# First attention of a four-layer transformer block on Trainium2: queries of 12 of 16 head pairs as Strassen block products

## The chip, the cores and the metric

The kernel runs on one core of one Trainium2 chip. Its engines are TensorE (PE, with its weight loads PEld), VectorE (DVE), ScalarE (ACT), GpSimd (POOL) and SyncE (SP, which only issues DMAs here). Each executes its own instruction list in order and they meet through semaphores. The metric is the device time of one execution in microseconds (us).

## The reference, cut to what matters

Four layers, each adding to x (4 batches of 256 tokens, width 512): a cross attention with 32 heads over 4 key/value groups, a routed linear layer, a second cross attention, and a gated feed-forward layer. The change concerns the first:

```python
def _L0_xattn_ref(latents, context, Wq, Wk, Wv, Wo):   # latents = layernorm(x), (4, 256, 512)
    hidden_states = jnp.concatenate([context, latents], axis=1)          # 64 + 256 keys
    q = (latents @ Wq).reshape(b, q_len, 4, 8, 128)                       # 32 heads of 128
    k = (hidden_states @ Wk).reshape(b, kv_len, 4, 128)
    v = (hidden_states @ Wv).reshape(b, kv_len, 4, 128)
    scores = jnp.einsum('bqhgd,bkhd->bhgqk', q, k) * scale
    attn = jax.nn.softmax(scores, axis=-1)
    out = jnp.einsum('bhgqk,bkhd->bqhgd', attn, v).reshape(b, q_len, 4096)
    return out @ Wo
x = x + _L0_xattn_ref(_layernorm(x, axis=-1), ctx, L0_xattn_Wq, L0_xattn_Wk, L0_xattn_Wv, L0_xattn_Wo)
```

## The kernel before, in words

All matrix work is done in a split form: a float32 operand is held as a high part (rounded to fp32r) and a low part (what is left of it), and a product is three matmuls, high x high, low x high and high x low (`product`, lines 1765 to 1767; all such matmuls bear these lines, whatever they compute). So whatever feeds PE needs two instructions: one that rounds it (the high part) and one that subtracts (the low part).

The first attention is a software pipeline of 64 steps (`STEPS`): 16 pairs of heads (`p`) times 4 batches. In the code a step is t = 8i + k; `s = t - 2` is the step whose scores are computed. One step has four units (`u`): the two heads of the pair times two tiles of 128 queries. In step t each engine's list holds, unit by unit:

- PE: the scores of step s (3 matmuls of 320 keys), the three transposes of step s-1's normalised probabilities, in units 0 and 2 half of the query projection of step t (6 matmuls of 512 tokens each), in units 1 to 3 the attention-value products of step s-2 into bank `psO` (8 matmuls), and in units 1 and 3 the output products with Wo of step s-4 (6 matmuls each, bank `psW`).
- DVE: the row maximum of the unit (`negmax`, line 1371), the low part of the transposed probabilities (line 1394), the reciprocal of the row sums of the unit before (`rinv`, line 1402), and once in a step the low parts of the query (line 1380) and of psO (`o_lo`, line 1385), and two additions into the residual `xres` (line 1365).
- ACT: the high parts of all these, and the exponentials (line 982) with their row sums.
- POOL: the normalisation of the unit's probabilities, two instructions (lines 711 and 715), once `rinv` is there; and ahead of the units of a step the splits of weights: `split_wq` for one head of the next pair at the head of steps k%4 = 3 and k%4 = 0, `split_wo` for the pair's Wo at k%4 = 2.
- SP: the loads of the raw weights, once the split has freed their place, and between them the K and V loads of the next group.

The query projection of a pair gives 256 outputs (2 heads) for 1024 tokens, a 2 x 2 grid of 128 x 512 blocks; each block sums 4 chunks of 128 inputs, 12 matmuls, one block in each of the pair's four steps. The blocks go through the two banks `psQ`. The order on each engine is written out by hand, as in the code below; the first steps and the drain are unrolled (`known` is true there), the others are in hardware loops of 8 steps.

The last layer already uses block products: `combine` (lines 798 to 814) makes four weight sums of 256 columns on POOL, and DVE adds seven products up.

## Time and profile before

| what | value |
|---|---|
| median of 3 runs | 1370.27 us (1369.78 to 1371.28) |
| the profiled execution | 1367.06 us, of it 1365.3 us span from the first to the last instruction |
| PE / DVE / ACT / POOL busy | 1321.0 / 906.0 / 734.3 / 633.0 us |
| scores of the first attention | from 109 us to 755 us of the span |

Times in the views are microseconds from the first instruction of the span, unless marked ns. Matmuls are pipelined, so the duration of one overlaps the next; what a matmul costs is the distance between starts. The profile's views used here are the page (busy times), windows (a stretch and its length, then the busy us of PE, PEld, DVE, ACT and POOL, each with its count of instructions, then the mean granted clock of PE as a share of 2.4 GHz, the DMA share and GB/s), the timeline of one engine, and the list of waits.

### The profile page before, as it was taken

Reading aid. Unit: us, or ns where it says so; the run is one execution under the profiler, and the core shown is the slowest. Engines: PE = TensorE matmul, PEld = TensorE weight load, DVE = VectorE, ACT = ScalarE, POOL = GpSimd, SP = SyncE. Lnnn points to the kernel's source line nnn. Section 1 sums busy time; section 2 is a strip of 40 time slices with the busy share of each in tenths; the row PEclk is TensorE's granted clock in tenths of the full one; section 3 lists DMA queues with packets and bytes.
Section 4 is the critical chain, followed back from the end, with each engine's and each line's share of the span. In section 5 each row is a group of like instructions: output and inputs, shape, how many; then the busy total and the mean of one; then the engine's idle time right before and its main releaser. Section 6 shows DMA issues by size and latency. Waiting matters only on the chain. (4 is left out here: it accounts for less than half of the span.)

```text
span 1365.3 us, 24787 instructions
## 1 busy us (share of the span) xinstructions
PE 1321.0 (97%) x7320; PEld 1149.5 (84%) x7320; DVE 906.0 (66%) x1910; ACT 734.3 (54%) x1990; POOL 633.0 (46%) x944
## 2 busy tenths in 40 slices
PE   7989999999999999999999897999999998899999
PEld 6889888888888888888888687999999986688887
DVE  6436666666666666666666766777877777776675
ACT  6556545554554545455445334777777776644541
POOL 2204554445545445544454114866666522455442
PEclk9999999999999999999999999999999999999999
DMA  7783101211012101121000102322222110121101
GB/s 245 239 254 120 32 24 39 67 42 31 31 33 71 35 31 31 33 86 35 15 15 0 51 28 74 90 82 82 75 79 81 58 47 32 55 70 47 46 31 62
DMA packets 73277, 88.60 MB, mean 65 GB/s; under 512 B 14210, under 2 KB 44930, under 8 KB 73092
## 3 DMA queue, kind: packets, MB, share of 16 engines
q1 hardware_dynamic: 73220, 87.91, 20.5%
q8 instruction: 28, 0.46, 0.1%
q14 instruction: 29, 0.24, 0.1%
HBM read 71.10 MB, written 16.78 MB: 64 GB/s over the span
## 5 line engine op out<-in xcount | busy, mean ns | idle before, releaser
L1765 PE MATMUL bank<-arena 128*128 128x512 f32 (+2 forms) x1024 | 371.9, 363 | 6.3 <-issue 2.4
L1767 PE MATMUL bank<-arena 128*128 128x512 f32 (+2 forms) x1024 | 366.3, 358 | 0.0
L1766 PE MATMUL bank<-arena 128*128 128x512 f32 (+2 forms) x1024 | 365.5, 357 | 0.0
L1371 DVE TENSOR_REDUCE negmax<-bank 128x1 f32<-128x320 f32 x256 | 125.8, 491 | 215.4 <-PE bank L1767 215.4
L974 ACT ACTIVATE arena<-bank 128x384 fp32r<-128x384 f32 x256 | 126.1, 493 | 239.3 <-PE bank L1869 239.0
L1765 PEld LDWEIGHTS bank<-arena 128*128 128x128 f32 x1024 | 193.5, 189 | 44.3 <-issue 6.5
L711 POOL TENSOR_SCALAR prob<-prob,rinv 128x64 f32<-128x64 f32 x256 | 81.6, 319 | 321.0 <-DVE rinv L1402 321.0
L1766 PEld LDWEIGHTS bank<-arena 128*128 128x128 f32 x1024 | 193.7, 189 | 34.8
L1767 PEld LDWEIGHTS bank<-arena 128*128 128x128 f32 x1024 | 193.4, 189 | 26.3
L1765 PE MATMUL bank<-xnT_hi,arena 128*128 128x512 f32 x392 | 164.8, 420 | 6.0 <-DVE kv_val L1624 2.5
L1394 DVE TENSOR_TENSOR arena<-bank,arena 128x384 fp32r<-128x384 f32 x256 | 141.0, 551 | 23.9 <-ACT arena L974 23.9
L715 POOL TENSOR_SCALAR prob<-prob,rinv 128x320 f32<-128x320 f32 x256 | 136.6, 533 | 43.2 <-POOL prob L711 43.2
L1767 PE MATMUL bank<-xnT_lo,arena 128*128 128x512 f32 x392 | 154.7, 395 | 0.0
L1766 PE MATMUL bank<-xnT_hi,arena 128*128 128x512 f32 x392 | 154.6, 394 | 0.0
L982 ACT ACTIVATE prob<-bank,negmax 128x320 f32<-128x320 f32 x256 | 134.0, 523 | 3.7 <-DVE negmax L1371 3.6
L1869 PE MATMUL bank<-ident,prob 128*128 128x128 f32 x768 | 125.0, 271 | 0.0
L1765 PE MATMUL bank<-arena,xnT_hi 128*128 128x256 f32 (+1 forms) x384 | 114.6, 298 | 8.3 <-ACT kv_val L883 5.4
L1766 PE MATMUL bank<-arena,xnT_lo 128*128 128x256 f32 (+1 forms) x384 | 113.8, 296 | 0.0
L1767 PE MATMUL bank<-arena,xnT_hi 128*128 128x256 f32 (+1 forms) x384 | 113.8, 296 | 0.0
L1050 ACT ACTIVATE prob<-bank,negmax 128x64 f32<-128x64 f32 x256 | 76.5, 324 | 49.9 <-DVE negmax L1504 49.6
L1869 PEld LDWEIGHTS bank<-ident,prob 128*128 128x128 f32 x768 | 99.6, 141 | 1.8
L1064 ACT ACTIVATE arena<-bank 64x512 fp32r<-64x512 f32 x128 | 76.0, 594 | 29.8 <-PE bank L1767 27.5
(201 smaller groups left out, 2620.0 us busy)
## 6 DMA issues: line engine op xcount, KB each, us to landing
wo_raw<-wo SPq DMA_DIRECT2D x24, 512.0 KB, 3.5
wq_wide<-wq1T SPq DMA_DIRECT2D x32, 256.5 KB, 2.7
wq_wide<-wq SPq DMA_DIRECT2D x32, 256.0 KB, 2.7
vscr<-arena SPq DMA_DIRECT2D x24, 256.0 KB, 3.3
arena<-kscr SPq DMA_DIRECT2D x24, 256.0 KB, 3.4
kscr<-arena SPq DMA_DIRECT2D x8, 512.0 KB, 3.0
arena<-vscr SPq DMA_DIRECT2D x16, 256.0 KB, 3.2
...
```

The lines of the kernel that those rows point to most:

```text
L711: pool.tensor_scalar(prob[:, r, keys:keys + S2], prob[:, r, keys - S2:keys], rinv[:, r, 0:1], 1.0, ALU.mult, ALU.mult).then_inc(a.norm, 1)
L715: pool.tensor_scalar(prob[:, r, 0:keys], prob[:, r, 0:keys], rinv[:, r, 0:1], 1.0, ALU.mult, ALU.mult).then_inc(a.norm, 1)
L974: act.activation(PT[:, 0, (k - 3) % 2, 0:nkt, u * P:(u + 1) * P], psT[u % 2][:, 0:nkt * P].rearrange("p (t q) -> p t q", t=nkt), ACT.Copy) ...
L982: act.activation(prob[:, r, 0:keys], psS[u % 2][:, 0:keys], ACT.Exp, bias=negmax[:, r, 0:1], accum_out=rowsum[:, r, 0:1]).then_inc(a.exp, 1)
L1050: act.activation(prob1[:, r, to * S2:to * S2 + S2], psS[u][:, h * S2:h * S2 + S2], ACT.Exp, bias=negmax[:, r, h:h + 1], accum_out=rowsum[: ...
L1064: act.activation(vw_place(0, k, hh, half), vw_banks(s)[hh][S2 * half:S2 * half + S2, :], ACT.Copy).then_inc(a.vw_hi, 1)
L1371: dve.tensor_reduce(negmax[:, r, 0:1], psS[u % 2][:, 0:keys], AX, ALU.max, negate=True).then_inc(a.negmax, 1)
L1394: dve.tensor_tensor(PT[:, 1, (k - 3) % 2, 0:nkt, cols], psT[u % 2][:, 0:nkt * P].rearrange("p (t q) -> p t q", t=nkt), PT[:, 0, (k - 3) % ...
L1765: pe.matmul(dst, wT[0], mv_[0], start=first, stop=False)
L1766: pe.matmul(dst, wT[1], mv_[0], start=False, stop=False)
L1767: return pe.matmul(dst, wT[0], mv_[1], start=False, stop=last)
L1869: last = pe.transpose(psT[u % 2][:, kt * P:(kt + 1) * P], prob[:, r, kt * P:(kt + 1) * P], ident[:])
```

## The change

For pairs 4 to 15 (`BLOCKED = 4`) the 2 x 2 x 2 block structure of the projection (outputs halved by head, inputs halved, tokens halved) is computed by seven block products with 42 matmuls instead of eight with 48. Three things come with it.

Tokens: four sums of token blocks (T1 to T4) are made once, by DVE and ACT in steps 4 to 15, and put where nothing is needed any more (part of `xnT`, `cT`, `brow` and half of `O`, `stage1`). `O` therefore has one buffer, not two; the output product follows one step sooner (step s-3).

Weights: POOL makes four sums of 256 columns for each pair (`sum_weights`) and splits seven factors of 256 columns (`split_factor`), in small pieces behind the normalisations of units (`between`); Wo's split is cut into three such pieces.

Results: products 1 to 7 go through the two banks `psQ`; ACT copies the first, DVE adds seven times (`block_sums`), and the high and low parts of the four query blocks are made from SBUF.

Beside it: the load of the router weights moves into the attention, the bias rows take a way through DRAM, and the order of the unrolled steps is longer.

```diff
+factor = wq.rearrange("p z j c -> p z (j c)").rearrange("p z (s c) -> p z s c", s=4)
+wsum = [flat[:, CW * m:CW * m + CW] for m in range(4)]
+u_sum = [kv_val[:, n, :] for n in range(2)]
+c_sum = bb_bc[:]
+def products(p, n):
+    return 4 * BLOCKED + 7 * (p - BLOCKED) + n
...
 def load_wq(p, j):
-    wait(sp, a.wq_split[j], p)
+    if p <= BLOCKED:
+        wait(sp, a.wq_split[j], p)
+    else:
+        sp.wait_ge(a.factor, 7 * (p - 1 - BLOCKED) + (2, 5)[j])
     sp.dma_start(wq_raw[:, j, :], wq0[2 * p + j]).then_inc(a.wq_in[j], 16)
...
+sp.wait_ge(bias_lo, 1)
+sp.dma_start(biascr, bias_hl.bitcast(F32)).then_inc(bias_stored, 16)
...
+sp.wait_ge(a.t_lo, 8)
+sp.dma_start(rl_raw[:], rl).then_inc(rl_in, 16)
...
+def split_wo(p, par, part=None):
+    if part in (None, 0):
...
+    elif part == 1:
+        pool.wait_ge(a.wo_hi, p + 1)
+        pool.tensor_tensor(wo[:, 1, par, 0], wo_raw[:, 0], wo[:, 0, par, 0], ALU.subtract)
...
+def split_factor(p, n, slot, src, free):
+    m = 7 * (p - BLOCKED) + n
+    pool.wait_ge(a.q, free)
+    settled(pool)
+    pool.tensor_scalar(factor[:, 0, slot, :], src, 1.0, 1.0, ALU.mult, ALU.mult).then_inc(a.factor_hi, 1)
+    pool.wait_ge(a.factor_hi, m)
+    pool.tensor_tensor(factor[:, 1, slot, :], src, factor[:, 0, slot, :],
+                       ALU.subtract).then_inc(a.factor, 1)
+def sum_weights(p, part):
+    m = 4 * (p - BLOCKED)
+    a11, a12, a21, a22 = [wq_raw[:, j, CW * d:CW * d + CW] for j in range(2) for d in range(2)]
+    s1, s2, s3, s4 = wsum
+    if part == 0:
+        pool.wait_ge(a.wq_in[1], 16 * (p + 1))
+        if isinstance(p, int) and p == BLOCKED:
+            pool.wait_ge(a.wq_in[0], 16 * (p + 1))
+        wait(pool, a.factor, 7 * (p - BLOCKED))
+        pool.tensor_tensor(s1, a21, a22, ALU.add).then_inc(a.w_sum, 1)
+        pool.tensor_tensor(s3, a11, a21, ALU.subtract).then_inc(a.w_sum, 1)
+    else:
+        pool.wait_ge(a.w_sum, m + 1)
+        pool.tensor_tensor(s2, s1, a11, ALU.subtract).then_inc(a.w_sum, 1)
+        pool.wait_ge(a.w_sum, m + 3)
+        pool.tensor_tensor(s4, a12, s2, ALU.subtract).then_inc(a.w_sum, 1)
...
+if k % 4 == 3 and known and t + 1 < 4 * BLOCKED:
     split_wq(2 * i + (k + 1) // 4, 0)
-if k % 4 == 0 and not (isinstance(t, int) and t >= STEPS):
+if k % 4 == 0 and known and t < 4 * BLOCKED:
     split_wq(2 * i + k // 4, 1)
-if k % 4 == 2 and not (isinstance(t, int) and t >= STEPS):
+if k % 4 == 2 and not blocked:
     split_wo(2 * i + k // 4, (k // 4) % 2)
+def between(u):
+    if k % 4 == 2 and not (known and t >= STEPS):
+        p = 2 * i + k // 4
+        if u == 0:
+            split_wo(p, (k // 4) % 2, 0)
+        if u in (1, 2):
+            split_wo(p, (k // 4) % 2, u)
+        if u == 3 and not (known and t + 2 >= STEPS):
+            pool.wait_ge(a.wq_in[0], 16 * (p + 2))
+            split_factor(p + 1, 1, 0, a11, products(p + 1, -2))
+    if k % 4 == 3 and not (known and t + 1 >= STEPS):
+        p = 2 * i + (k + 1) // 4
+        begins = known and p == BLOCKED
+        if u < 2:
+            sum_weights(p, u)
+        if u == 2:
+            if begins:
+                split_factor(p, 1, 0, a11, 4 * BLOCKED - 1)
+            else:
+                split_factor(p, 2, 1, a12, products(p, -1))
+        if u == 3:
+            if begins:
+                split_factor(p, 2, 1, a12, 4 * BLOCKED - 1)
+            else:
+                split_factor(p, 3, 2, wsum[1], products(p, 0))
+    if k % 4 == 0 and not (known and t >= STEPS):
+        p = 2 * i + k // 4
+        if u == 0 and known and t == 4 * BLOCKED:
+            split_factor(p, 3, 2, wsum[1], 4 * BLOCKED)
+        if u == 0:
+            split_factor(p, 4, 3, wsum[2], products(p, 0))
+        if u == 2:
+            split_factor(p, 5, 0, a22, products(p, 1))
+    if k % 4 == 1 and not (known and t >= STEPS):
+        p = 2 * i + k // 4
+        if u == 0:
+            split_factor(p, 6, 1, wsum[0], products(p, 2))
+        if u == 2:
+            split_factor(p, 7, 2, wsum[3], products(p, 3))
...
+ for u in range(UNITS):
+    if live:
...
             pool.tensor_scalar(prob[:, r, 0:keys], prob[:, r, 0:keys], rinv[:, r, 0:1],
                                1.0, ALU.mult, ALU.mult).then_inc(a.norm, 1)
+    if blocked:
+        between(u)
...
+pool.wait_ge(a0.q, Q_DONE)
+pool.memset(brow[:].bitcast(F32), 0.0).then_inc(brow_zero, 1)
...
+blocked, p = (not known or 4 * BLOCKED <= t < STEPS), 2 * i + k // 4
+def query_hi(p_, n, j, half, src):
+    act.wait_ge(a.block_sum, 7 * (p_ - BLOCKED) + (1, 4, 5, 7)[n])
+    act.activation(Q[:, 0, j, 512 * half:512 * half + 512], src, ACT.Copy).then_inc(a.q_hi, 1)
 for u in range(UNITS):
-    if u == 3 and live(t):
+    if blocked and k % 4 == 0 and u == 0:
+        act.wait_ge(a.q, products(p, 1))
+        act.wait_ge(a.q_lo, 4 * p)
+        act.activation(u_sum[0], psQ[0][:], ACT.Copy).then_inc(a.p1, 1)
+    if blocked and k % 4 == 0 and u == 2:
+        query_hi(p, 0, 0, 0, c_sum)
+    if blocked and k % 4 == 1 and u == 3:
+        query_hi(p, 1, 1, 0, c_sum)
+    if blocked and k % 4 == 2 and u == 2:
+        query_hi(p, 2, 1, 1, u_sum[1])
+    if blocked and k % 4 == 3 and u == 0:
+        query_hi(p, 3, 0, 1, u_sum[0])
...
-wait(act, a.wo_sum, 2 * (s - 4))
-act.activation(O[:, 0, (k - 5) % 2, :], psO[:], ACT.Copy).then_inc(a.o_hi, 1)
+wait(act, a.wo_sum, 2 * (s - 3))
+act.activation(O[:, 0, 0, :], psO[:], ACT.Copy).then_inc(a.o_hi, 1)
...
+def query_lo(p_, n, j, half, src):
+    dve.wait_ge(a.q_hi, 4 * p_ + n + 1)
+    hi, lo = (Q[:, z, j, 512 * half:512 * half + 512] for z in range(2))
+    dve.tensor_tensor(lo, src, hi, ALU.subtract).then_inc(a.q_lo, 1)
+def block_sums(u):
+    if k % 4 == 0 and u == 1:
+        dve.wait_ge(a.q, products(p, 2))
+        dve.wait_ge(a.p1, p - BLOCKED + 1)
+        dve.wait_ge(a.q_lo, 4 * p)
+        dve.tensor_tensor(c_sum, psQ[1][:], u_sum[0], ALU.add).then_inc(a.block_sum, 1)
+    if k % 4 == 0 and u == 3:
+        query_lo(p, 0, 0, 0, c_sum)
+        dve.wait_ge(a.q, products(p, 3))
+        dve.wait_ge(a.block_sum, done + 1)
+        dve.tensor_tensor(u_sum[0], psQ[0][:], u_sum[0], ALU.add).then_inc(a.block_sum, 1)
+    if k % 4 == 1 and u == 1:
+        dve.wait_ge(a.q, products(p, 4))
+        dve.wait_ge(a.block_sum, done + 2)
+        dve.tensor_tensor(u_sum[1], psQ[1][:], u_sum[0], ALU.add).then_inc(a.block_sum, 1)
+    if k % 4 == 1 and u == 3:
+        dve.wait_ge(a.q, products(p, 5))
+        dve.wait_ge(a.block_sum, done + 3)
+        dve.wait_ge(a.q_lo, 4 * p + 1)
+        dve.tensor_tensor(c_sum, u_sum[1], psQ[0][:], ALU.subtract).then_inc(a.block_sum, 1)
+    if k % 4 == 2 and u == 0:
+        query_lo(p, 1, 1, 0, c_sum)
+    if k % 4 == 2 and u == 1:
+        dve.wait_ge(a.q, products(p, 6))
+        dve.wait_ge(a.block_sum, done + 4)
+        dve.tensor_tensor(u_sum[1], psQ[1][:], u_sum[1], ALU.add).then_inc(a.block_sum, 1)
+        dve.tensor_tensor(u_sum[0], psQ[1][:], u_sum[0], ALU.add).then_inc(a.block_sum, 1)
+    if k % 4 == 2 and u == 3:
+        query_lo(p, 2, 1, 1, u_sum[1])
+        dve.wait_ge(a.q, products(p, 7))
+        dve.wait_ge(a.block_sum, done + 6)
+        dve.tensor_tensor(u_sum[0], psQ[0][:], u_sum[0], ALU.add).then_inc(a.block_sum, 1)
+    if k % 4 == 3 and u == 1:
+        query_lo(p, 3, 0, 1, u_sum[0])
...
+def block_product(p, n, bank_, slot, tokens):
+    pe.wait_ge(a.factor, 7 * (p - BLOCKED) + n)
+    for d in range(2):
+        done = product(bank_[:], hl(factor, slot, slice(d * HD, (d + 1) * HD)),
+                       [t_[:, d] for t_ in tokens], d == 0, d == 1)
+    done.then_inc(a.q, 1)
+def block_products(u):
+    b11, b21 = (pair(xnT_hi, xnT_lo, slice(n, n + 2), first) for n in (0, 2))
+    b22 = pair(xnT_hi, xnT_lo, slice(2, 4), second)
+    p = 2 * i + (k + 1) // 4
+    done = 7 * (p - BLOCKED)
+    if k % 4 == 3 and u == 3 and not (known and t == STEPS - 1):
+        wait(pe, a.block_sum, done)
+        pe.wait_ge(a.q_lo, 4 * p - 1)
+        block_product(p, 1, psQ[0], 0, b11)
+    if k % 4 == 0 and u == 0:
+        pe.wait_ge(a.q_lo, 4 * p)
+        block_product(p, 2, psQ[1], 1, b21)
+    if k % 4 == 0 and u == 2:
+        pe.wait_ge(a.p1, p - BLOCKED + 1)
+        if known and p == BLOCKED:
+            pe.wait_ge(a.t_lo, 6)
+        block_product(p, 3, psQ[0], 2, T2)
+    if k % 4 == 1 and u == 0:
+        pe.wait_ge(a.block_sum, done + 1)
+        block_product(p, 4, psQ[1], 3, T3)
+    if k % 4 == 1 and u == 2:
+        pe.wait_ge(a.block_sum, done + 2)
+        block_product(p, 5, psQ[0], 0, T4)
+    if k % 4 == 2 and u == 0:
+        pe.wait_ge(a.block_sum, done + 3)
+        block_product(p, 6, psQ[1], 1, T1)
+    if k % 4 == 2 and u == 2:
+        pe.wait_ge(a.block_sum, done + 4)
+        block_product(p, 7, psQ[0], 2, b22)
...
+late = b >= 2 and not (known and s < 4 * BLOCKED)
+pe.wait_ge(a.q_lo, s - b + 4 if late else s - b % 2 + j + 1)
...
+if not known or 4 * BLOCKED - 1 <= t < STEPS:
+    block_products(u)
+if u % 2 == 0 and known and 0 <= t < 4 * BLOCKED:
...
+for t in range(2 * UNROLL):
+    step(t // UNROLL, t % UNROLL)
+pe.wait_ge(a.t_lo, 8)
...
-if u % 2 and live(s - 4):
+if u % 2 and live(s - 3):
-    w, tau = s - 4, u // 2
+    w, tau = s - 3, u // 2
```

## Rows read from the trace of the kernel before

**Rows 1.** page, busy us of each engine (share of span) and instructions

```profile
PE 1321.0 (97%) x7320; PEld 1149.5 (84%) x7320; DVE 906.0 (66%) x1910; ACT 734.3 (54%) x1990; POOL 633.0 (46%) x944
```

**Rows 2.** windows, busy us: PE, PEld, DVE, ACT, POOL, then PEclk, DMA share, GB/s

```profile
720.00:740.00 20.00, 20.00 (x110) 17.41 (x109) 12.56 (x31) 10.21 (x28) 9.97 (x18) 1.00 0.00 0
```

**Rows 3.** timeline of PE, steps 63 and 64 (start us, duration us)

```profile
730.40 0.30 PE L1765 MATMUL bank<-arena 128*128 128x320 f32 x1
...
731.08 0.48 PE L1765 MATMUL bank<-xnT_hi,arena 128*128 128x512 f32 x1
...
732.55 0.30 PE L1765 MATMUL bank<-arena 128*128 128x320 f32 x1
...
738.22 0.30 PE L1765 MATMUL bank<-arena 128*128 128x320 f32 x1
...
740.83 0.30 PE L1765 MATMUL bank<-arena 128*128 128x320 f32 x1
...
742.65 0.47 PE L1765 MATMUL bank<-arena 128*128 128x512 f32 x1
...
748.90 0.30 PE L1765 MATMUL bank<-arena 128*128 128x320 f32 x1
```

**Rows 4.** timeline of DVE in step 64

```profile
741.87 0.68 DVE L1385 TENSOR_TENSOR arena<-bank,arena 128x512 fp32r<-128x512 f32 x1
```

**Rows 5.** timeline of POOL, steps 63 and 64

```profile
734.84 0.32 POOL L711 TENSOR_SCALAR prob<-prob,rinv 128x64 f32<-128x64 f32 x1 [0.39 <-DVE rinv L1402]
...
740.64 0.32 POOL L711 TENSOR_SCALAR prob<-prob,rinv 128x64 f32<-128x64 f32 x1 [1.81 <-DVE rinv L1402]
...
743.85 0.32 POOL L711 TENSOR_SCALAR prob<-prob,rinv 128x64 f32<-128x64 f32 x1 [2.19 <-DVE rinv L1402]
...
744.84 0.32 POOL L711 TENSOR_SCALAR prob<-prob,rinv 128x64 f32<-128x64 f32 x1
```

**Rows 6.** timeline of POOL, splits of Wq and Wo in the first attention

```profile
317.46 0.62 POOL L682 TENSOR_SCALAR arena<-wq_wide 128x512 fp32r<-128x512 f32 x1
...
318.16 1.29 POOL L685 TENSOR_TENSOR arena<-wq_wide,arena 128x512 fp32r<-128x512 f32 x1
...
319.43 0.32 POOL L711 TENSOR_SCALAR prob<-prob,rinv 128x64 f32<-128x64 f32 x1
...
348.62 1.05 POOL L692 TENSOR_SCALAR arena<-wo_raw 128x1024 fp32r<-128x1024 f32 x1
...
349.75 2.41 POOL L694 TENSOR_TENSOR arena<-wo_raw,arena 128x1024 fp32r<-128x1024 f32 x1
```

**Rows 7.** timeline of POOL, weight sums in the last layer

```profile
1184.67 0.73 POOL L809 TENSOR_TENSOR prob<-prob 128x256 f32<-128x256 f32 x1
...
1185.37 0.74 POOL L810 TENSOR_TENSOR prob<-prob 128x256 f32<-128x256 f32 x1
...
1186.07 1.19 POOL L812 TENSOR_TENSOR prob<-prob 128x256 f32<-128x256 f32 x1
```

**Rows 8.** timeline of DVE beside these sums

```profile
1185.76 0.90 DVE L1619 TENSOR_TENSOR arena<-wo_raw,arena 128x512 fp32r<-128x512 f32 x1
```

**Rows 9.** timeline of PE, waits after the first attention, idle in brackets

```profile
765.82 0.47 PE L1765 MATMUL bank<-arena 128*128 128x512 f32 x1 [1.52 <-issue]
...
852.23 0.47 PE L1765 MATMUL bank<-arena 128*128 128x512 f32 x1 [1.89 <-DMA arena<-vscr]
```

**Rows 10.** windows of 2 us around these waits, columns as in rows 2

```profile
764.00:766.00 2.00, 0.48 (x3) 0.21 (x2) 0.97 (x2) 0.98 (x3) 0.00 (x0) 1.00 0.91 369
...
852.00:854.00 2.00, 1.77 (x6) 1.48 (x7) 0.68 (x2) 0.77 (x2) 1.92 (x3) 0.82 0.00 0
...
854.00:856.00 2.00, 2.00 (x11) 1.96 (x10) 1.91 (x4) 1.60 (x3) 1.92 (x2) 0.50 0.48 131
...
856.00:858.00 2.00, 2.00 (x16) 2.00 (x15) 1.10 (x2) 0.70 (x5) 2.00 (x4) 0.83 0.00 0
```

**Rows 11.** waits in the first attention: us in total, times, longest us

```profile
DVE negmax L1371 <- PE bank L1767: 209.0, 180, 1.4
```

More of the change, by code:

```diff
@@ L698, in step @@
                     s, ks = t - 2, (k - 2) % UNROLL
-                    live = not isinstance(t, int) or 0 <= s < STEPS
-                    if k % 4 == 3 and not (isinstance(t, int) and t + 1 >= STEPS):
+                    known = isinstance(t, int)
+                    live = not known or 0 <= s < STEPS
+                    blocked = not known or 4 * BLOCKED - 1 <= t < STEPS
+                    a11, a12, _, a22 = [wq_raw[:, j, CW * d:CW * d + CW] for j in range(2) for d in range(2)]
+                    if k % 4 == 3 and known and t + 1 < 4 * BLOCKED:
@@ L716, in step @@
                                                1.0, ALU.mult, ALU.mult).then_inc(a.norm, 1)
-                for t in range(-1, UNROLL - 1):
+                        if blocked:
+                            between(u)
+                for t in range(-1, 3 * UNROLL - 1):
                     step(t // UNROLL, t % UNROLL)
-                with pool.Fori(0, STEPS // UNROLL - 1) as i:
+                with pool.Fori(2, STEPS // UNROLL - 2) as i:
                     step(i, UNROLL - 1)
@@ L990, in attention @@
                     act.wait_ge(kv_stored[n], stored(NB, n))
-                act.wait_ge(const_in, 16 * 5)
+                act.wait_ge(const_in, 16 * 4)
                 act.activation(bias_hl[:, 0, :], bias_raw, ACT.Copy).then_inc(bias_hi, 1)
-                with act.Fori(1, STEPS // UNROLL) as i:
+                for t in range(UNROLL, 2 * UNROLL):
+                    step(1, t - UNROLL)
+                act.wait_ge(a.q, 4 * BLOCKED)
+                for d in range(2):
+                    act.activation(T1[0][:, d], t1_sum[d], ACT.Copy).then_inc(a.t_hi, 1)
+                act.wait_ge(a.t_lo, 6)
+                with act.Fori(2, STEPS // UNROLL) as i:
                     for k in range(UNROLL):
@@ L1006, in _ @@
             ln_hi(1, 0)
+            act.wait_ge(rl_in, 16)
             act.activation(rlw[:, 0, :], rl_raw[:], ACT.Copy).then_inc(f0_hi, 1)
@@ L1363, in add @@
                         wait(dve, a.wo_added, m)
-                        row = xres[:, TPB * (kw % 4) + tau, :]
-                        dve.tensor_tensor(row, wo_bank(m, known)[0][:], row, ALU.add).then_inc(a.wo_added, 1)
+                        row_ = xres[:, TPB * (kw % 4) + tau, :]
+                        dve.tensor_tensor(row_, wo_bank(m, known)[0][:], row_, ALU.add).then_inc(a.wo_added, 1)
+                    blocked, p = (not known or 4 * BLOCKED <= t < STEPS), 2 * i + k // 4
+                    done = 7 * (p - BLOCKED)
@@ L1367, in step @@
                     for u in range(UNITS):
                         r = (UNITS * (k - 2) + u) % RING
+                        if known and 4 <= t < 13:
+                            token_sums(u)
                         if live(s):
@@ L1374, in step @@
                                 block_out(LATE + 2 + s)
-                        if u == 3 and live(t):
+                        if blocked:
+                            block_sums(u)
+                        if u == 3 and known and 0 <= t < 4 * BLOCKED:
                             kq = k % UNROLL
```

164 lines of the change are left out of this document (119 added, 45 removed).

## The prediction, made before the result was known

> **What bounds the kernel now.** I read the page's busy times first [rows 1]: PE is busy 97% of the span, the others 46 to 66%. The windows say where this holds: in the first attention PE is busy 20.00 us of every 20, at full clock, while DVE has 12.56, ACT 10.21 and POOL 9.97 [rows 2]; this is one of 31 such rows from 120 to 740 us, and PE has 20.00 in each. So there each matmul that goes is worth its place in PE's order, but only as long as nobody makes PE wait. The timeline of PE shows what a place is worth, and it holds both kinds of step that I need [rows 3]. Step 63 is whole: 730.40 to 740.83, 10.43 us. Six query matmuls, half a step's projection, go from 731.08 to 732.55: 1.47 us. Step 64 has no query left to project: 740.83 to 748.90, 8.07 us. That is 2.36 us less, where two halves of 1.47 us would be 2.94: 0.58 us is not got back. The row at 742.65 shows most of why: unit 1's first attention-value matmul waits for psO, which DVE's o_lo frees at 741.87 + 0.68 = 742.55 [rows 4]. In a whole step unit 0's query half covers that.
>
> POOL's timeline is the other half of the argument. A normalisation (two instructions) takes 0.99 us when the next follows at once, 743.85 to 744.84 [rows 5]. Relative to the start of their step, units 0 and 2 are normalised from 4.44 us (734.84) and 10.24 us (740.64), and unit 3 only in the next step, 3.02 us in (743.85). These starts are set by DVE's reciprocals, which come one unit late; POOL waits for them, and what is put behind such a wait can't come earlier.
>
> **The change part by part.** *Matmuls.* A pair of heads goes from 48 to 42, for 12 pairs: 72 fewer. Where they go matters. Product 1 of a pair lies in unit 3 of the step before (k%4 = 3), the others in units 0 and 2 of steps 0, 1, 2, which so stay 10.43 us. Step 3 has no query work in units 0 and 2 and one product in unit 3: the short step plus one half, 8.07 + 1.47 = 9.54 us, 0.89 saved. There are 11 of these (steps 19 to 59): -9.8 us. Step 63 becomes a short step: -2.4. Step 15 has its old 12 matmuls and product 1: +1.5. If the 72 brought their whole 17.6 us, it would be 7.0 more than these -10.7; that is the o_lo wait, and nothing in the change removes it (ACT's o_hi already waited for the output products of the step before).
>
> *Pipeline one step shorter.* The output product follows one step sooner, so one step's twelve of them leave the drain, where PE is not full: between 0 and -2.9 us (2 x 1.47); I take -1.5.
>
> *Loads and bias rows.* SP's load of the next weights waits for factors 2 and 5 (step 0) instead of the splits (steps 3 and 0); the K and V loads of the next group stand behind them in SP's queue and are wanted two steps, some 20 us, later: 0. If a load came late, POOL would wait in its queue and PE behind it, as long as the load is late. The router weights move from the prologue into the attention, brow is zeroed by POOL after its last normalisation, and the bias rows go through DRAM with one load instead of four: nothing of it is wanted before the router stage. 0, or a little gained in the prologue.
>
> *DVE and ACT.* Per pair DVE gets seven sums of a 128x512 bank, at most 0.68 us each by the nearest row [rows 4], ACT one more copy. That is 4.8 us in 41.7, so DVE goes from 63% to some 74%. DVE waits for PE's scores 180 times in this stage, 209.0 us, 1.2 on average [rows 11]; each unit gets one such sum or, in unit 3 of steps 0 and 2, a sum behind the query's low part, which was there before. They fit into these waits: 0. In step 1 a query copy on ACT stands ahead of unit 3's exponentials and holds o_hi a little, but there unit 0's product covers it; where a short step has no such cover the o_lo wait is counted already. The token sums (steps 4 to 12) fall into the same waits of DVE: 0. If the cover failed, it is rival C.
>
> *POOL, the part that decides.* Before, a pair's query weights were split in two halves of 512 columns, two instructions and 1.97 us each (317.46 to 319.43) [rows 6]. Now there are seven factors of 256 columns, each one tensor_scalar and one tensor_tensor, and four sums. A tensor_tensor of 256 takes 0.70 us from start to start (1184.67 to 1185.37) [rows 7]. The tensor_scalar of 256 isn't in the trace: between 0.32 us (64 columns) and 0.62 us (512) [rows 5, 6], by the slope 0.40. With the 0.08 us hand-over a factor is 0.40 + 0.08 + 0.70 = 1.2 us (bounds 0.99, half of 1.97, and 1.4). Sums: 1.40 us for the first two, 1.48 for the two that depend on them. Wo's split (1.05 + 2.41 us [rows 6]) is cut in three in step 2; with the waits there it is through before unit 3's normalisation, so it delays nothing.
>
> Now follow POOL through a step 3, in us from that step's start. It can normalise unit 3 of step 2 from 3.02 on. Then, all in its one queue: that normalisation 0.99, factor 1 1.2, unit 0's normalisation 0.99, two sums 1.40, unit 1's 0.99, two sums 1.48, unit 2's 0.99, factor 2 1.2. Together 9.24, so factor 2 is there at 12.3. PE wants it for product 2 right after unit 0's scores and transposes of the next step: 9.54 + 0.68 (730.40 to 731.08) = 10.2. PE waits 2.0 us, with its whole queue behind it: scores, and so maxima and exponentials of unit 1. What is late next is nothing more: POOL catches up in steps 0 and 1, where only two factors a step are due, and meets the next pair's step 3 in the same state. So it recurs in each pair.
>
> One addition. The query's low part now subtracts two SBUF tensors on DVE; before, every subtraction and addition of this loop on DVE read a PSUM bank. In the last layer, POOL's sum at 1186.07 took 1.19 us instead of 0.74 beside a DVE subtraction with two SBUF inputs (1185.76) [rows 7, 8]. The fourth low part falls at about 3.2 us of step 3, into this chain: up to +0.45. I take 2.4 us a pair (bounds 1.6 with factors of 0.99, and 2.9 with both worst): 11 x 2.4 = +26.4. The Trainium skill, GPSIMD Engine Reference, section Key points, says that POOL shares its SBUF interfaces with VectorE and meets contention from instructions with two SBUF inputs; the trace agrees (1.19 against 0.74 us), and by it the 0.45 belongs in the chain; without it the sum would be up to 11 x 0.45 = 5 us less.
>
> *The first blocked pair* has no step ahead in which to prepare. Factor 1 stands behind unit 2's normalisation of step 15 (10.24 + 0.99 + 1.2 = 12.4); PE wants it at 7.82 + 0.68 = 8.5: 3.9 us. Factor 2 stands behind unit 3's (3.02 + 0.99 + 1.2 = 5.2 in step 16); wanted at 0.68: 4.5. Factor 3 stands behind unit 0's of step 16, which starts 2.29 us after unit 1's scores (732.55 to 734.84); PE has two units of 2.84 for 732.55 to 738.22, so 2.29 + 0.99 + 1.2 = 4.5 against 2.84 + 0.68 = 3.5: 1.0. Together +9.4.
>
> *Clock.* A waiting PE can lose its clock. After the idle 1.89 us before 852.23 the granted clock is 0.82, 0.50 and 0.83 in the next three stretches of 2 us (1.00 is 2.4 GHz, 0.50 is 1.2), a loss of 2 x (0.18 + 0.50 + 0.17) = 1.7 us; the idle 1.52 us before 765.82 left it at 1.00 [rows 9, 10]. My waits are 0.25 us shorter when counted as idle (the transposes' ends overlap): 2.15 us in eleven pairs, 3.6 and 4.2 in the first. So between 0 and 13 losses; the two long ones and about half of the others are likeliest, as 2.15 lies little above 1.89: 8 x 1.7 = +13.6. [...]
>
> **Sum.** -9.8 - 2.4 + 1.5 - 1.5 + 26.4 + 9.4 + 13.6 = +37.2. The profiled execution took 1367.06 us (span 1365.3 and 1.8 around it), 3.2 below the median 1370.27 of the three runs: 1404.3 for such an execution, 1407 for the median.
>
> **The rivals.**
> *The clock holds* (A). All as above without the 13.6: +23.6, 1394. For it: the 1.52 us row; against it: the 1.89 us row. Chance 0.30.
> *The clock is lost at every wait* (D). Thirteen times 1.7: +45.7, 1416. For it: each of my waits is above 1.89; against it: by little. Chance 0.14. [...]
> *POOL is in time* (B), the other side. If factor 2 is ready by 10.2, that is if the eight pieces take at most 7.2 us instead of 9.24, and the first pair's waits hide too, what is left is -9.8 - 2.4 + 1.5 - 1.5 = -12.2: 1358. With the first pair's 9.4 still paid it decides only below 0.25 us a pair (2.8 / 11). For it: POOL is idle half of the time. Against it: that idle time lies in steps 0 and 1, and four of the eight pieces are measured normalisations that can't shrink. Chance 0.11.
> *DVE becomes the bound* (C). If the sums delay each softmax by one of them, 0.6 us in 48 steps, +29 on top of A: 1423. Against it: the 1.2 us that DVE waits in a unit [rows 11]. Chance 0.05.
> *Losses and gains cancel*, within 0.2%: 0.02.
>
> **How the numbers follow.** The forecast, POOL's lateness with the clock lost in some pairs, has 0.38. No clock loss, factors of 0.99 and -2.9 in the drain give 1.5 - 9.8 - 2.4 - 2.9 + 17.6 + 9.4 = +13.4: 1384. Waits of 2.9, 13 losses and nothing from the drain give 1.5 - 9.8 - 2.4 + 31.9 + 9.4 + 22.1 = +52.7: 1423. The range 1384 to 1420 leaves out B, C and the edge of D. Faster by over 0.2% (2.7 us, about what measurement can tell): 0.11; within: 0.02; slower: 0.87.
>
> **What would show it.** In PE's timeline, once in four steps, about 2.4 us before a product's first matmul right after unit 0's transposes, ended by POOL's factor write; waits of about 4 us twice near step 15; a short step of 9.5 us ahead of each. In POOL's timeline, no gap from the first third of step 3 to factor 2. In the stretches of 2 us, clock below 1.00 in some of the stretches behind the waits. Steps 0 to 2 should otherwise stay 10.43 us. Wrong it would be if POOL showed waits in step 3 (then B), or PE waits in every step (then C).

## The result and the profile after

The changed kernel takes 1417.24 us (median of 4 runs, 1414.38 to 1418.70) against 1370.78 of the kernel before (median of 4): a ratio of 1.0336, 95% interval 1.0317 to 1.0356. That is slower, as forecast, by 46 us where 37 were forecast. The profiled execution took 1414.38 us, span 1412.4, 47.1 more than before's. Of the runs further down, three single executions that took 2426, 2851 and 5605 us are left out of all medians (the 1362.4 in experiment 9's expectation still counts one).

Its busy times, to be read beside [rows 1]:

```profile
PE 1320.1 (93%) x7248; PEld 1141.5 (81%) x7248; DVE 980.8 (69%) x2020; ACT 740.8 (52%) x2010; POOL 733.8 (52%) x1124
```

PE has 72 matmuls fewer, but is busy as long as before, 1320.1 us against 1321.0, as part of its work ran at a lower clock (below); it is 93% of a longer span. DVE, ACT and POOL got the 75, 7 and 101 us of the new sums and splits, and none is near full. Two neighbouring windows, columns as in [rows 2]:

```profile
600.00:620.00 20.00, 16.84 (x88) 14.04 (x87) 13.30 (x30) 9.71 (x26) 14.64 (x27) 1.00 0.22 70
620.00:640.00 20.00, 20.00 (x109) 17.34 (x108) 14.65 (x35) 9.50 (x27) 10.63 (x23) 1.00 0.20 62
```

A stretch that holds one pair's start has 16.84 us of PE, the next one all 20. So PE waits around the start of each pair, and the waits view says for whom (first attention; us in total, times, longest us):

```profile
DVE negmax L1627 <- PE bank L2029: 184.8, 148, 8.1
...
PE bank L2027 <- POOL arena L747: 34.6, 14, 4.6
...
PE bank L2027 <- DVE arena L1651: 6.0, 11, 0.5
PE bank L2027 <- issue: 3.9, 11, 0.4
```

34.6 us are waits for a factor that POOL writes at line 747: 11 regular ones, and three of the first pair. DVE still waits for PE 148 times [rows 11], so DVE is not the bound. Now PE's timeline through one step 3 and into the next step (step starts at 335.67 and 346.12), to be read beside [rows 3]:

```profile
335.67 0.30 PE L2027 MATMUL bank<-arena 128*128 128x320 f32 x1
...
337.15 0.38 PE L2027 MATMUL bank<-arena 128*128 128x320 f32 x1 [0.55 <-DVE arena L1651]
...
338.51 0.47 PE L2027 MATMUL bank<-arena 128*128 128x512 f32 x1 [0.36 <-issue]
...
342.83 0.48 PE L2027 MATMUL bank<-xnT_hi,arena 128*128 128x512 f32 x1
...
346.12 0.30 PE L2027 MATMUL bank<-arena 128*128 128x320 f32 x1
...
349.30 0.50 PE L2027 MATMUL bank<-xnT_hi,arena 128*128 128x512 f32 x1 [2.26 <-POOL arena L747]
```

Product 1 stands at 342.83, and product 2 waits 2.26 us at 349.30, ended by POOL's factor. The step is 10.45 us long, not 9.54, because of two more waits, 0.55 at 337.15 and 0.36 at 338.51. POOL in the same step, beside [rows 5 to 7]:

```profile
339.71 0.32 POOL L828 TENSOR_SCALAR prob<-prob,rinv 128x64 f32<-128x64 f32 x1 [0.21 <-DVE rinv L1659]
...
340.94 0.40 POOL L745 TENSOR_SCALAR arena<-wq_wide 128x256 fp32r<-128x256 f32 x1
341.42 0.74 POOL L747 TENSOR_TENSOR arena<-wq_wide,arena 128x256 fp32r<-128x256 f32 x1
...
343.12 0.76 POOL L760 TENSOR_TENSOR rl_out<-wq_wide 128x256 f32<-128x256 f32 x1
...
345.54 0.73 POOL L764 TENSOR_TENSOR rl_out<-rl_out,wq_wide 128x256 f32<-128x256 f32 x1
...
348.04 0.40 POOL L745 TENSOR_SCALAR arena<-wq_wide 128x256 fp32r<-128x256 f32 x1
348.53 0.72 POOL L747 TENSOR_TENSOR arena<-wq_wide,arena 128x256 fp32r<-128x256 f32 x1
349.23 0.32 POOL L828 TENSOR_SCALAR prob<-prob,rinv 128x64 f32<-128x64 f32 x1
```

From 339.71 on POOL has no gap but the 0.17 us between a normalisation's two instructions: unit 3's normalisation, factor 1 (340.94), unit 0's, two sums from 343.12, unit 1's, two sums from 345.54, unit 2's, factor 2 (348.04 to 349.25). A factor takes 0.40 + 0.08 + 0.72 = 1.2 us as estimated. The two unforeseen waits begin in step 2, where POOL's subtraction of half of Wo meets DVE's third query low part:

```profile
334.10 1.29 POOL L734 TENSOR_TENSOR arena<-wo_raw,arena 128x512 fp32r<-128x512 f32 x1
```

```profile
334.11 1.82 DVE L1532 TENSOR_TENSOR arena<-kv_val,arena 128x512 fp32r<-128x512 f32 x1
335.86 0.68 DVE L1566 TENSOR_TENSOR kv_val<-bank,kv_val 128x512 f32<-128x512 f32 x1
336.46 0.54 DVE L1651 TENSOR_TENSOR arena<-bank,arena 128x384 fp32r<-128x384 f32 x1
...
339.85 0.72 DVE L1532 TENSOR_TENSOR arena<-kv_val,arena 128x512 fp32r<-128x512 f32 x1
```

The same instruction takes 1.82 us at 334.11 and 0.72 at 339.85. Behind it in DVE's list stand the last block sum (335.86), whose result ACT copies ahead of o_hi, and the low part of unit 3 (336.46) that PE awaits at 337.15. 11 of the 12 third low parts took 1.82 us, the other low parts of the blocked pairs 0.68 to 0.72. In these 11 POOL's subtraction began 0.01 to 0.03 us ahead of DVE's and took 1.29 us. The 12th went the other way round: DVE's began 0.03 us ahead and kept its 0.68, POOL's took 1.81, and PE had neither of the two small waits in that pair.

```profile
378.41 1.81 POOL L734 TENSOR_TENSOR arena<-wo_raw,arena 128x512 fp32r<-128x512 f32 x1
```

```profile
378.38 0.68 DVE L1532 TENSOR_TENSOR arena<-kv_val,arena 128x512 fp32r<-128x512 f32 x1
```

The first pair:

```profile
246.65 0.77 PE L2027 MATMUL bank<-xnT_hi,arena 128*128 128x512 f32 x1 [4.60 <-POOL arena L747]
...
257.74 0.80 PE L2027 MATMUL bank<-xnT_hi,arena 128*128 128x512 f32 x1 [4.35 <-POOL arena L747]
...
265.73 0.50 PE L2027 MATMUL bank<-cT_hi,arena 128*128 128x512 f32 x1 [0.60 <-POOL arena L747]
```

4.60, 4.35 and 0.60 us. And the clock (the last three columns are granted clock, DMA share, GB/s), behind the wait that ended at 349.30 and around the one that ended at 481.05, 2.27 us long:

```profile
350.00:352.00 2.00, 2.00 (x13) 1.77 (x12) 0.55 (x2) 0.22 (x1) 1.35 (x3) 1.00 0.57 131
480.00:482.00 2.00, 0.95 (x2) 0.83 (x3) 0.71 (x3) 0.00 (x0) 1.75 (x5) 0.69 0.00 0
482.00:484.00 2.00, 2.00 (x6) 1.54 (x5) 0.00 (x0) 0.00 (x0) 1.09 (x2) 0.50 0.77 256
484.00:486.00 2.00, 2.00 (x12) 1.77 (x12) 1.39 (x3) 1.07 (x4) 0.00 (x0) 0.95 0.16 39
```

The first keeps full clock, the second falls to half. Only this one of the 11 regular waits did; each of the two long ones did too.

Where the 47.1 us went, from the starts of the same unit's transposes in both traces:

| stretch | forecast | measured |
|---|---|---|
| fill, steps 2 to 5 | 0 | +3.4 |
| step 15 and the first pair's waits | +10.9, with 2 lost clocks +14.3 | +16.4 |
| 11 regular pairs: waits / clock / short steps | +26.4 / +10.2 / -9.8 | +27.7 / +1.5 / -1.0 (in all +28.6) |
| step 63 | -2.4 | -1.4 |
| drain to the router's first matmul (781.76 before, 829.88 after) | -1.5 | +1.1 |
| behind it | 0 | -1.0 |
| sum | +37.2 | +47.1 |

In a regular pair the wait costs 2.52 us from start to start. Of the ten pairs from step 18 to step 58 eight took 44.2 to 44.3 us against 41.7 before, one 43.2 (without the two small waits) and one 45.7 (with the lost clock). In the first pair the 9.55 us of idle time are 10.1 from start to start, and 246.65 to 252 and 257.74 to 262 at half clock cost half their length, 4.8; with 1.5 for product 1 in step 15 that is the 16.4. The last two rows belong together: each kernel lost its clock once about here, the one after ahead of the router's first matmul (822 to 826), the one before behind it (781 to 785).

### The profile page after: what moved, and what is told of

It is laid out like the page before. It is cut to its first block and busy times, and to the rows that moved or that the text cites. A ratio compares the mean times of both kernels' runs of the same rounds, so it can differ in the third digit from the quotient of the medians.

```text
span 1412.4 us, 24858 instructions
## 1 busy us (share of the span) xinstructions
PE 1320.1 (93%) x7248; PEld 1141.5 (81%) x7248; DVE 980.8 (69%) x2020; ACT 740.8 (52%) x2010; POOL 733.8 (52%) x1124
## 5 line engine op out<-in xcount | busy, mean ns | idle before, releaser
L2027 PE MATMUL bank<-arena 128*128 128x512 f32 (+2 forms) x1048 | 386.1, 368 | 17.7 <-issue 6.6
L2029 PE MATMUL bank<-arena 128*128 128x512 f32 (+2 forms) x1072 | 386.1, 360 | 0.0
L2028 PE MATMUL bank<-arena 128*128 128x512 f32 (+2 forms) x1048 | 375.8, 359 | 0.0
L2027 PEld LDWEIGHTS bank<-arena 128*128 128x128 f32 x1048 | 198.9, 190 | 61.0 <-issue 21.5
L2028 PEld LDWEIGHTS bank<-arena 128*128 128x128 f32 x1048 | 199.2, 190 | 34.4
L2029 PEld LDWEIGHTS bank<-arena 128*128 128x128 f32 x1072 | 203.0, 189 | 28.7
L828 POOL TENSOR_SCALAR prob<-prob,rinv 128x64 f32<-128x64 f32 x256 | 88.0, 344 | 263.5 <-DVE rinv L1659 263.2
L832 POOL TENSOR_SCALAR prob<-prob,rinv 128x320 f32<-128x320 f32 x256 | 143.8, 562 | 42.5 <-POOL prob L828 42.1
L2027 PE MATMUL bank<-xnT_hi,arena 128*128 128x512 f32 x296 | 125.4, 424 | 40.0 <-POOL arena L747 34.0
L2029 PE MATMUL bank<-xnT_lo,arena 128*128 128x512 f32 x296 | 118.1, 399 | 0.0
L2028 PE MATMUL bank<-xnT_hi,arena 128*128 128x512 f32 x296 | 118.0, 399 | 0.0
L2027 PEld LDWEIGHTS bank<-xnT_hi,arena 128*128 128x128 f32 x296 | 56.8, 192 | 54.4 <-POOL arena L747 27.1
```

Of the source, the lines that this page charges most:

```text
L828: pool.tensor_scalar(prob[:, r, keys:keys + S2], prob[:, r, keys - S2:keys], rinv[:, r, 0:1], 1.0, ALU.mult, ALU.mult).then_inc(a.norm, 1)
L832: pool.tensor_scalar(prob[:, r, 0:keys], prob[:, r, 0:keys], rinv[:, r, 0:1], 1.0, ALU.mult, ALU.mult).then_inc(a.norm, 1)
L2027: pe.matmul(dst, wT[0], mv_[0], start=first, stop=False)
L2028: pe.matmul(dst, wT[1], mv_[0], start=False, stop=False)
L2029: return pe.matmul(dst, wT[0], mv_[1], start=False, stop=last)
```

## The experiments

All are edits of the kernel after, except where said; line numbers shift by a few. The theory: POOL reaches factor 2 late because of the order of its pieces, the small waits come from DVE and POOL holding up each other, and the first pair's waits are order too. The main rivals: POOL is too full whatever the order; the block sums hold DVE.

**1. Factor 2 ahead of the sums.**

```diff
-    sp.wait_ge(a.factor, 7 * (p - 1 - BLOCKED) + (2, 5)[j])
+    sp.wait_ge(a.factor, 7 * (p - 1 - BLOCKED) + (3, 5)[j])
...
-if u < 2:
-    sum_weights(p, u)
-if u == 2:
-    ...split_factor(p, 2, 1, a12, products(p, -1))
+if u == 0:
+    split_factor(p, 2, 1, a12, products(p, -1))      # regular pairs
+if u in (1, 2):
+    sum_weights(p, u - 1)
```

> Factor 2 of each regular pair is split ahead of the four weight sums instead of behind them (and the load over block A11 and A12 waits for factor 3 instead of factor 2); nothing else moves. Theory (order on POOL: the sums stand ahead of a split that doesn't need them): factor 2 is ready some 2.7 us before TensorE asks, the 11 waits of 2.26 us at product 2 are gone and none takes their place, since factor 3 still ends where it did (0.5 us before product 3 is then wanted): 11 x 2.5 = 27 us and the one lost clock of 1.7 us less, 1388 us. Rival (POOL is too full from the Wo split to factor 3, the order does not matter): the wait moves to product 3 or to the transposes behind it with most of its length, 1410 us or more. In both the waits of the first pair (4.6, 4.35, 0.6) and those of 0.55 and 0.36 in the short step stay.

1386.44 us (ratio 1.0113, 1.0096 to 1.0130). Its waits in the first attention (PE):

```profile
PE bank L2028 <- POOL arena L747: 9.6, 3, 4.6
...
PE bank L2028 <- DVE arena L1652: 6.1, 11, 0.6
```

The three of the first pair are left of POOL's 14; the 11 regular ones are gone and the small ones stay. So it was the order: 30.8 us for moving one piece. A pair took 41.74 us, still no better than before.

**2. Factor 1 between Wo's parts**, so that another piece of POOL meets the third low part.

```diff
-if u in (1, 2):
-    split_wo(p, (k // 4) % 2, u)
-if u == 3 ...:  split_factor(p + 1, 1, 0, a11, ...)
+if u in (2, 3):
+    split_wo(p, (k // 4) % 2, u - 1)
+if u == 1 ...:  split_factor(p + 1, 1, 0, a11, ...)
```

> Factor 1 of the next pair is split between the high part and the low parts of Wo, so that in step 2 a 256-wide split (0.40 + 0.74 us) and no 512-wide subtraction (1.29) stands on POOL where VectorE makes the third query low part; POOL's work is the same. Theory (the two engines hold up each other: VectorE's subtraction with both operands in SBUF took 1.82 us there beside the 512-wide one of POOL, 0.69 to 0.72 elsewhere): it takes 0.7 to 0.9 again, the waits of 0.55 and 0.36 us in the short step go, the short step is 9.5 to 9.6 us instead of 10.45, and the kernel 8 to 10 us shorter, 1408 us; the wait at product 2 stays at 2.2 to 2.6 since POOL's chain begins earlier with it. Rival 1 (that subtraction is slow for its place in VectorE's own order, whatever POOL does): it stays at 1.8, the time at 1416 to 1418. Rival 2 (the wait at product 2 takes up what the short step gives): short step 9.5, wait 3.2 to 3.4, the time 1417.

1415.67 us (1.0326, 1.0309 to 1.0343): by the time alone rival 2 or nothing. The low part, though, did what the theory said, and the waits of 0.55 and 0.36 are gone (0.24 is left of the second):

```profile
335.42 0.93 DVE L1532 TENSOR_TENSOR arena<-kv_val,arena 128x512 fp32r<-128x512 f32 x1
```

It takes 0.92 to 0.93 us in ten pairs. What took the gain back is in the windows behind product 2's wait at 349.77, 2.35 us long:

```profile
350.00:352.00 2.00, 2.00 (x6) 1.57 (x6) 0.00 (x0) 0.00 (x0) 1.64 (x4) 0.57 0.47 131
352.00:354.00 2.00, 2.00 (x9) 1.83 (x9) 0.86 (x2) 0.22 (x1) 0.00 (x0) 0.58 0.00 0
```

The clock is lost there, and behind 7 of the 11 waits (2.31 to 2.44 us) instead of 1 (2.26 to 2.37). Pairs without a loss took 43.4 to 43.5 us, 0.8 less than after's 44.25; those with one 44.8 to 45.1. Six more losses of 1.5 us eat up ten times 0.84.

**3. The first pair earlier.**

```diff
+if known and t == 4 * BLOCKED - 3 and u in (0, 2):
+    sum_weights(BLOCKED, u // 2)
...
-if u == 2:  split_factor(p, 1, 0, a11, 4 * BLOCKED - 1)      # step 15
-if u == 3:  split_factor(p, 2, 1, a12, 4 * BLOCKED - 1)
+if u < 2:   split_factor(p, 1 + u, u, (a11, a12)[u], 4 * BLOCKED - 1)
+if u == 3:  split_factor(p, 3, 2, wsum[1], 4 * BLOCKED)
```

> Only the first pair of the new scheme: its four sums are made two steps earlier (step 13), and its factors 1 to 3 in step 15 behind the first, second and fourth normalisation instead of behind the third, the fourth and the next step's first. Theory (the 4.6, 4.35 and 0.6 us there are POOL's order alone and they cost the clock): these waits fall under 0.5 each, the granted clock from 244 to 264 us stays at 1.00, and the kernel is 9.5 + 4.6 = 14 us shorter, 1403 us. Rival (the waits are those of the token sums' low parts or of the clock, not POOL's): at least 4 us of waits and the half clock stay there, 1411 us or more. All regular pairs as in the kernel after.

1402.53 us (1.0232, 1.0215 to 1.0249), 14.7 less than the kernel after. None of the three waits is left, only a new one of 0.54 us for a normalisation at 246.50, and the granted clock from 240 to 270 us is 1.00.

**4. All three** (no further edit).

> The three edits together. If they are independent: 1417 - 29 - 9 - 14 = 1365 us, 5 us under the kernel before, with the pair at 40.9 to 41.2 us against 41.72 before. Rival (the block products' own work on VectorE and POOL holds the pair at 41.7 or more, whatever the order): 1372 us or more, with new waits spread over VectorE's low parts.

1364.15 us (0.9958, 0.9941 to 0.9974): faster than the kernel before, and a pair takes 40.83 us, the 41.71 less the 0.89 that the prediction gave the matmuls. The rival, that the block sums hold DVE or POOL, falls.

**5. The first two edits together** (no further edit).

> The edits of the first two experiments together (factor 2 ahead of the sums, factor 1 ahead of Wo's low parts), without that of the first pair. The second edit alone brought 1.6 us, and the reading is that it did shorten ten pairs by 0.84 us each but that the 11 waits at product 2 then cost the clock 7 times (half clock for 3 to 4 us, 1.5 us each) instead of once. Theory: with those waits gone no clock is lost outside the first pair, and the edit shows its own worth of 8 to 9 us against the first experiment's 1386.4: 1378 us, 40.8 us a pair. Rival (the edit is worth what it showed alone): 1385 us.

1374.92 us (1.0039, 1.0026 to 1.0052), 11.5 less than experiment 1. A pair went from 41.74 to 40.83, 9.1 us over the regular pairs; 1.1 us are step 63's, which had the same small waits, and 1.2 the first pair's, where the clock was back sooner. So the second edit is worth 9 us where no wait puts the clock at stake.

**6. One sum more on POOL**, its result never read.

```diff
 if u < 2:
     sum_weights(p, u)
+if u == 0 and not begins:
+    pool.tensor_tensor(wsum[3], wq_raw[:, 1, 0:CW], wq_raw[:, 1, CW:2 * CW], ALU.add)
```

> The kernel after with one more 256-wide sum on POOL in each regular step 3, whose result is written over and never read: POOL's chain to factor 2 gets 0.70 us longer. The 11 waits go from 2.26 to 2.97 us, 7.7 us in all. Theory (a wait of this kind loses the clock in some pairs and not in others, the more often the longer it is): at 2.97 us it is lost in 10 or 11 of 11, 1.5 us each instead of once: 7.7 + 14 = 22 us more than the kernel after, 1439 us. Rival (where TensorE keeps the clock it does so for its place in the program, not for the length of the wait): one or two losses, 1425 us.

1436.38 us (1.0497, 1.0473 to 1.0520), 19 more than the kernel after. The 11 waits are 2.96 to 3.08 us, and the clock fell behind each of them, by 1.7 us summed over stretches of 1 us, 3.4 behind the last. The rival, that the place in the program decides, falls. One wait, and the windows behind it:

```profile
351.56 0.50 PE L2029 MATMUL bank<-xnT_hi,arena 128*128 128x512 f32 x1 [3.03 <-POOL arena L747]
```

```profile
352.00:354.00 2.00, 2.00 (x9) 1.69 (x8) 0.00 (x0) 0.00 (x0) 1.60 (x3) 0.71 0.41 131
354.00:356.00 2.00, 2.00 (x8) 1.71 (x7) 1.69 (x4) 1.12 (x4) 0.00 (x0) 0.50 0.00 0
```

**7. Product 1 in unit 1**, on top of experiment 4.

```diff
-if k % 4 == 3 and u == 3 and not (known and t == STEPS - 1):
+first_one = known and t == 4 * BLOCKED - 1
+if k % 4 == 3 and u == (3 if first_one else 1) and not (known and t == STEPS - 1):
```

> The three edits together (1364.15) and product 1 of a pair moved from unit 3 to unit 1 of the step before, ahead of the first attention-value product (step 15 keeps unit 3). There TensorE has 0.58 us of a short step in which it waits for VectorE's low part of psO, as nothing stands in unit 0 or 1 of that step; factor 1 is ready since step 2. Theory: the six matmuls fill that wait, the short step becomes 10.43 - 1.47 = 8.96 us instead of 9.54, 11 x 0.58 = 6.4 us less: 1358 us, a pair of 40.2 us. Rival (product 1 then waits itself, for VectorE's last sum to free its bank or for factor 1, or units 2 and 3 find their softmax late): 1363 us or more, with waits of 0.3 to 0.6 us in units 1 to 3.

1360.78 us (median of 3; 0.9936, 0.9914 to 0.9957): by the medians 3.4 less than experiment 4, not 6.4. A pair takes 40.62 instead of 40.83, which is 2.3 in eleven. Unit 1 grew by 0.88 instead of 1.47, so the psO wait was filled as the theory had it (0.59). But product 3, at 456.04, now starts on the heels of POOL's factor 3, 0.3 us late, as POOL has no gap up to there:

```profile
455.25 0.73 POOL L747 TENSOR_TENSOR arena<-rl_out,arena 128x256 fp32r<-128x256 f32 x1
```

```profile
455.54 0.49 PE L2168 MATMUL bank<-ident,prob 128*128 128x128 f32 x3
456.04 0.50 PE L2023 MATMUL bank<-cT_hi,arena 128*128 128x512 f32 x1
```

**8. The kernel before with the shorter pipeline alone.**

```diff
-if u % 2 and live(s - 4):
-    w, tau = s - 4, u // 2
+if u % 2 and live(s - 3):
+    w, tau = s - 3, u // 2
```

> The kernel before with one part of the change alone: the output product follows one step sooner (step s-3 instead of s-4), with both buffers of O kept and the query projection as it was. The prediction gave that part -1.5 us (12 matmuls less in the drain). Theory from the trace after (all steps from the fourth on start 2.7 us later, as the twelve output matmuls begin in a step that had room neither for them, and the drain loses more in new waits than it saves): +2.7 at the fill and between -1.5 and +1.1 at the drain, 1372 to 1374 us. Rival (the prediction's): 1368 to 1369 us, with no shift at the fill.

1369.47 us (1.0006, 0.9996 to 1.0016). Theory and rival each missed one half. All steps from step 6 on do start 2.75 us later, as the theory had it, and the drain gives the 2.75 back: the router's first matmul starts at 781.77, before at 781.76. So the shorter pipeline is worth nothing, and the kernel after's longer drain has another cause. Here, with two buffers of O, ACT's last o_hi ends PE's part of the drain as follows, and after it in the kernel after:

```profile
770.94 0.60 ACT L968 ACTIVATE arena<-bank 128x512 fp32r<-128x512 f32 x1 [4.32 <-PE bank L1904]
```

```profile
817.90 0.60 ACT L1119 ACTIVATE arena<-bank 128x512 fp32r<-128x512 f32 x1 [5.74 <-PE bank L2029]
818.39 0.29 ACT L1016 ACTIVATE std<-mv,eps 128x2 f32<-128x2 f32 x1
```

From PE's last wait for psO to this copy it is 3.5 us there (767.45 to 770.94) and 4.9 in the kernel after (812.98 to 817.90), at full clock in both. With one buffer the copy waits for the output products of the step before, and the square root of the next layer norm (818.39) stands behind it in ACT's list.

**9. POOL laid out anew**, on top of experiment 7. The edit, in short:

```diff
+if k % 4 == 1 and u in (1, 3):  split_wo(p, (k // 4) % 2, u // 2)
-if k % 4 == 2:  u == 1: factor 1, u in (2, 3): split_wo parts 1, 2
+if k % 4 == 2:  u == 0: factor 1, u == 2: split_wo part 2, u == 3: factor 2
-if k % 4 == 3:  u == 0: factor 2, u in (1, 2): sums, u == 3: factor 3
+if k % 4 == 3:  u in (0, 1): sums, u == 2: factor 3
```

> The kernel with product 1 in unit 1 (1362.4), whose pair took 40.62 us instead of the 40.24 expected, since product 3 waited some 0.3 us for factor 3 on a POOL without a gap. POOL's pieces are laid out anew: Wo's high part and first low part go two places into step 1, factor 1 is the first piece of step 2, Wo's second low part the third, factor 2 the fourth, and the sums and factor 3 stand behind units 0, 1 and 2 of step 3. Theory: factor 3 comes 2 us earlier, its wait goes, a pair takes 40.3 us: 11 x 0.3 = 3.3 us less, 1359 us. Rival (the 512-wide subtraction, now in step 1, holds up another two-input subtraction of VectorE, the second query low part): 1362 us or more, with a low part of 1.5 us or more at the head of step 2.

1357.04 us (median of 5; 0.9915, 0.9900 to 0.9930), by the medians 3.7 less than experiment 7. The low part at the head of step 2 takes 0.71 to 0.72 us, so the rival falls. A pair takes 40.34 to 40.35 us, and from 115 to 745 us PE waits twice, at 130 and 246:

```profile
PE bank L2023 <- POOL prob L826: 0.7, 2, 0.5
```

**10. Both buffers of O in the drain**, on top of experiment 9.

```diff
+def o_place(w, known):
+    return w % 2 if known and w >= STEPS - 4 else 0
...
-wait(act, a.wo_sum, 2 * (s - 3))
-act.activation(O[:, 0, 0, :], psO[:], ACT.Copy)
+wait(act, a.wo_sum, 2 * (w - 1 if known and w > STEPS - 4 else w))
+act.activation(O[:, 0, o_place(w, known), :], psO[:], ACT.Copy)
```

> The same and, in the last four steps of the drain alone, both buffers of O again (the place of the token sum T3 is free by then), so that ScalarE's high part of psO does not wait for the output products of the step before, and the square root for the next layer norm behind it in ScalarE's list neither. Theory (the one buffer of O is what made the drain of the changed kernel longer: from the last wait on psO to the layer norm's first transpose 8.13 us against 5.11 where the shorter pipeline had both buffers): 3 us less than the run beside it, 1356 us. Rival (the layer norm waits for the last output products and additions anyway): 0 to 0.5 us less.

1355.75 us (0.9901, 0.9886 to 0.9915). The median is 1.3 us lower than in experiment 9, less than the theory's 3 and more than the rival's 0.5, and the two intervals overlap, so the time does not decide. The traces do: the router's first matmul comes 2.9 us earlier, experiment 9 first:

```profile
770.51 0.39 PE L2023 MATMUL bank<-arena,xnT_hi 128*128 128x256 f32 x1 [1.30 <-DVE arena L1686]
```

```profile
767.62 0.58 PE L2029 MATMUL bank<-arena,xnT_hi 128*128 128x256 f32 x1 [1.30 <-DVE arena L1692]
```

The 8.13 us of the expectation held a lost clock of 1.7; without it the stretch from the wait to the layer norm was 6.5 us (754.77 to 761.30) with one buffer and 5.1 (753.34 to 758.42) with two. This version is the fastest here, 15 us under the kernel before:

```profile
PE 1303.7 (97%) x7248; PEld 1134.5 (84%) x7248; DVE 970.0 (72%) x2020; ACT 739.9 (55%) x2010; POOL 733.4 (54%) x1124
```

## Why the prediction came out as it did, by its steps

The bound was read rightly: a full PE, and the place where its queue meets POOL's. Main step, *POOL's chain*: factor 2 at 12.3 us of the step was forecast and PE's wish at 10.2, a stall of 2.4 us with the collision; 2.52 was measured, 11 times, and experiment 1 shows that its cause is the order. Both ends of the stall came about 1 us later than forecast: POOL reached unit 3's normalisation at 4.0 us of the step instead of 3.02 and had factor 2 at 13.6 instead of 12.3, and PE wanted it at 11.1 instead of 10.2. The two small waits lie ahead of both ends, so the stall kept its size; the chain itself took 9.5 us, against 9.24 and up to 0.45 for the collision. POOL caught up in steps 0 and 1 as forecast. *First pair*: 3.9, 4.5 and 1.0 us forecast, 4.60, 4.35 and 0.60 idle measured; experiment 3 takes them away.

*Short steps, -9.8*: missed. The matmuls' place was worth its 0.88 us (experiment 4), but only one pair of the first ten got it in the kernel after, the one in which DVE's subtraction began ahead of POOL's. The step that failed is the cover for DVE: "They fit into these waits: 0". It counted DVE's instructions at 0.68 us, and the prediction looked for the collision of DVE and POOL at the fourth low part in POOL's chain only, not at the third, where DVE is the one held up. Experiments 2 and 5 show 0.84 to 0.91 us a pair. Step 63 lost 1.0 in the same way. The Trainium skill, GPSIMD Engine Reference, section Key points, names this contention between the two engines; the trace agrees, with 1.82 us against 0.68 to 0.72 on VectorE's side.

*Clock, +13.6*: the price of a loss was right for a regular wait (1.7 forecast, 1.7 summed over the stretches, 1.5 in a pair's length) and low for the two long ones (3.4 each by the same sum), and the number was wrong: 8 losses were forecast, and one regular wait lost it in the profiled execution, besides the two long ones, whose work at half clock cost 4.8 together: 6.3 in all. The same term would have come right in experiment 2, with 7 regular losses, and rival D's case is that of experiment 6, 11 of 11. The Trainium skill, TensorE: Matmul & The Clock Gate, section "HAM oscillation — how this bites in real kernels", tells of a kernel that was throttled anew at every one of its waits, of some 3 to 5 us each. Here the waits of 2.96 us and more agree, as each of them lost the clock; those of 2.26 to 2.37 us lost it once in 11.

*Pipeline one step shorter, -1.5*: missed on both sides. What the drain gives back (2.75) the fill has paid before (2.75, experiment 8), and the one buffer of O takes 2.9 of it away again (experiment 10); the prediction noted that o_hi waits for the output products of the step before, and put no price on it in the drain. The other 0.65 us of the fill go where the token sums begin, and were not tried. *Step 15* was as forecast; *loads and bias rows* at nothing, and no wait for a load showed.

So the forecast was 10 us short: +8.8 for the short steps, +5.0 for fill and drain, +1.0 for step 63, +2.0 for the stalls, -7.3 for the clock: 9.5. That the time lies in the range is in part luck, as 16.8 us of missed cost stand against 7.3 of clock losses that did not come. By the time alone it would be rival D (1416), but D's mechanism is not what happened: one of 11 regular waits lost the clock. Rival B put the change without the waits at -12.2; experiment 4, which takes the waits away, has -6.2, the rest being what fill and drain take. Experiment 9 gets to B's 1358 only with product 1 in another place. What kept the change from a gain was order, not work.

## What to carry to other kernels

When work is cut into pieces behind the waits of an in-order engine, list for each piece when its consumer wants it and what it needs, and put first what is due first; a piece that needs nothing of the ones ahead of it (factor 2, which needs no sum) cost 30.8 us by standing behind four sums. Before counting an engine's new work as covered, look at what the other engines do at that very moment: the cover of 1.2 us a unit was there, and an instruction that took 1.1 us longer, because another engine's began 0.03 us or less ahead of it, used it up. A stall of PE has two prices, its length and the clock behind it, and the second can hide the gain of a good edit, as in experiment 2.
